# The softplus of a Mamba-style scan moved from VectorE and GpSimd to TensorE and ScalarE, spread over two rounds

### What is the reference?

```python
dbl = jnp.einsum('bkdl,kcd->bkcl', xs, x_proj_W)
dts, Bmat, Cmat = jnp.split(dbl, [R, R + N], axis=2)
delta = jax.nn.softplus(jnp.einsum('bkrl,kdr->bkdl', dts, dt_W) + dt_b[None, :, :, None])
A = -jnp.exp(A_logs).reshape(K, Di, N)
...
def step(h, inp):
    d, u, Bv, Cv = inp
    dA = jnp.exp(d[..., None] * A)
    h = h * dA + (d * u)[..., None] * Bv[:, :, None, :]
    return (h, jnp.einsum('bkdn,bkn->bkd', h, Cv))
```

### What does the change do?

Softplus is split as before into a large branch and a small one, but the minimum, the products and the sums are gone from DVE and POOL: PE adds the terms in PSUM (three and four matmuls with an identity or a constant), ACT takes over the exponential, one more Relu and the copy of delta to `st`. DVE makes d*u from PSUM. POOL takes half of the B product of `k` = 2 besides `k` = 3, and for that one more row of B is loaded. PE sums one `k` at a time (four tiles) in place of a pair, and does the last two sums of the round before, and the spread of B, ahead of its softplus work. The projections and the first half of softplus run three rounds ahead, the rest two. The loops over chunks are written out.

```diff
-                        src = bc_dram[p:p + 1].rearrange("o (k j) l -> o j k l", j=NJ)[:, j, NK - 1:, :]
-                        sp.dma_start(at[:, BL:CN + NK, :], src.to_broadcast([DG, NK + 1, CH])).then_inc(w, 16)
+                        src = bc_dram[p:p + 1].rearrange("o (k j) l -> o j k l", j=NJ)[:, j, NK - 2:, :]
+                        sp.dma_start(at[:, BL:CN + NK, :], src.to_broadcast([DG, NK + 2, CH])).then_inc(w, 16)
...
-                def sum_states(T, off, s):
-
-                    pe.wait_ge(p_s, done(PAIRS, T.t(off), s))
-                    if s < 2:
+                def sum_states(T, off, k):
+
+                    pe.wait_ge(p_s, done(PAIRS, T.t(off), 2 * k + 1))
+                    if k == 0:
                         pe.wait_ge(yev, done(1, T.t(off - 1)))
-                    for i in (0, 1):
-                        g = 2 * (s % 2) + i
-                        mm = pe.matmul(y_ps[g * DG:(g + 1) * DG, 0:CH], sum_n[:], prod[:, s % 4, i, :],
-                                       start=(s < 2), stop=(s >= PAIRS - 2), tile_position=(0, g * DG))
+                    for g in range(NG):
+                        mm = pe.matmul(y_ps[g * DG:(g + 1) * DG, 0:CH], sum_n[:],
+                                       prod[:, (2 * k + g // 2) % 4, g % 2, :],
+                                       start=(k == 0), stop=(k == NK - 1), tile_position=(0, g * DG))
                     mm.then_inc(y_mm, 1)
+
+                def prep_small(T, off):
+                    t = T.t(off)
+                    pe.wait_ge(dt_r, done(1, t))
+                    pe.wait_ge(dt_u, done(1, t - 1))
+                    pe.matmul(S, ident[:], da[:], start=True, stop=False)
+                    pe.matmul(S, ident[:], de[:], start=False, stop=False)
+                    pe.matmul(S, neg_ident[:], dq[:], start=False, stop=True).then_inc(dt_w, 1)
+
+                def prep_delta(T, off):
+                    pe.wait_ge(dt_ln, done(1, T.t(off)))
+                    pe.matmul(S, neg_log[:], ones[:, 0:1].to_broadcast([P, CH]), start=True, stop=False)
+                    pe.matmul(S, ident[:], dq[:], start=False, stop=False)
+                    pe.matmul(S, ident[:], dr[:], start=False, stop=False)
+                    pe.matmul(S, ident[:], da[:], start=False, stop=True).then_inc(dt_mm, 1)
 
                 def prep_z(T, off):
...
                 def body(T):
                     v, v1 = T.u * NC + T.c, (T.u + 1) * NC + T.c
                     spread_b(T, 0, 1)
-                    m_read(T)
-                    x_made(T)
-                    prep_z(T, 2)
-                    sum_states(T, -1, 6)
-                    sum_states(T, -1, 7)
+                    sum_states(T, -1, 2)
+                    sum_states(T, -1, 3)
                     spread_b(T, 0, 2)
-                    sum_states(T, 0, 0)
-                    prep_bc(T, 2)
-                    spread_b(T, 1, 0)
-                    sum_states(T, 0, 1)
-                    sum_states(T, 0, 2)
-                    if T.i == 2:
-                        conv(v1, T.c, (0, 1, 2), T)
-                    sum_states(T, 0, 3)
+                    prep_small(T, 2)
                     if T.i == 0:
                         pe.wait_ge(yev, done(1, T.t(-1)))
                         tail_mean(v, T.c, T)
+                    if T.i == 2:
+                        conv(v1, T.c, (0, 1, 2), T)
+                    sum_states(T, 0, 0)
+                    spread_b(T, 1, 0)
                     if T.i == 1:
                         tail_var(v, T)
                     if T.i == 2:
                         conv(v1, T.c, (3, 4, 5), T)
                     if T.i == 3:
                         tail_out(v, T)
-                    sum_states(T, 0, 4)
-                    sum_states(T, 0, 5)
+                    prep_delta(T, 2)
+                    sum_states(T, 0, 1)
+                    m_read(T)
+                    x_made(T)
+                    prep_z(T, 3)
+                    prep_bc(T, 3)
...
                 def prep_z(T, off):
                     t, q = T.t(off), T.q(off)
                     act.wait_ge(z_mm, done(1, t))
-                    act.wait_ge(dt_p, done(1, t - 1))
+                    act.wait_ge(dt_mm, done(1, t - 1))
                     act.activation(da[:], M, ACT.Abs, bias=col("dt_b", q)).then_inc(z_abs, 1)
-                    act.wait_ge(dt_q, done(1, t - 1))
-                    act.activation(dr[:], M, ACT.Identity, bias=dt_shift[:, q:q + 1]).then_inc(z_x, 1)
+                    act.activation(dr[:], M, ACT.Relu, bias=col("dt_b", q)).then_inc(z_x, 1)
                     act.wait_ge(z_abs, done(1, t))
-                    act.activation(E, da[:], ACT.Exp, scale=-1.0).then_inc(dt_e, 1)
+                    act.activation(de[:], da[:], ACT.Exp, scale=-1.0).then_inc(dt_e, 1)
 
                 def prep_over(T, off):
                     t = T.t(off)
                     act.wait_ge(dt_e, done(1, t))
-                    act.wait_ge(dt_d, done(1, t - 1))
-                    act.activation(dq[:], E, ACT.Relu, bias=neg_small[:]).then_inc(dt_over, 1)
+                    act.activation(dq[:], de[:], ACT.Relu, bias=neg_small[:]).then_inc(dt_over, 1)
+
+                def prep_far(T, off):
+                    t = T.t(off)
+                    act.wait_ge(dt_e, done(1, t))
+                    act.activation(da[:], da[:], ACT.Relu, bias=two_log_small[:], scale=2.0).then_inc(dt_r, 1)
+
+                def prep_near(T, off):
+                    act.wait_ge(dt_w, done(1, T.t(off)))
+                    act.activation(da[:], S, ACT.Exp, bias=log_small[:], scale=-0.5).then_inc(dt_s, 1)
 
                 def prep_ln(T, off):
+                    act.wait_ge(dt_w, done(1, T.t(off)))
+                    act.activation(dq[:], dq[:], ACT.Ln, bias=one_small[:]).then_inc(dt_ln, 1)
+
+                def prep_delta(T, off):
                     t = T.t(off)
-                    act.wait_ge(dt_min, done(1, t))
-                    act.activation(da[:], dw[:], ACT.Exp, scale=-0.5).then_inc(dt_w, 1)
-                    act.wait_ge(dt_over, done(1, t))
-                    act.activation(E, dq[:], ACT.Ln, bias=one_small[:]).then_inc(dt_ln, 1)
+                    act.wait_ge(dt_mm, done(1, t))
+                    if off == 2:
+                        act.wait_ge(w_store, 32 * t)
+                    elif off == 1:
+                        act.wait_ge(w_store, 32)
+                    act.copy(st[:, 0, :], S).then_inc(dt_d, 1)
 
                 def prep_bc(T, off):
                     act.wait_ge(bc_mm, done(1, T.t(off)))
-                    act.wait_ge(bb_mm, done(NK - 1, T.t(off - 2), NK - 2))
+                    if off == 2:
+                        act.wait_ge(bb_mm, done(NK - 1, T.t(0), NK - 2))
                     act.copy(bcs[:, T.par(off), :], m_ps[0:2 * N, 0:CH]).then_inc(bc_f, 1)
...
                 def body(T):
                     v0, v = T.u * NC, T.u * NC + T.c
                     decay(T, 0, 2)
-                    prep_z(T, 2)
+                    prep_bc(T, 2)
                     decay(T, 0, 3)
-                    prep_over(T, 2)
                     carry(T, 0)
                     if T.i == 1:
                         tail_sq(v0, T.c)
                     if T.i == 3:
                         tail_affine(v, T.c)
                     decay(T, 0, 4)
-                    prep_bc(T, 2)
                     decay(T, 0, 5)
                     carry(T, 1)
+                    prep_near(T, 2)
                     prep_ln(T, 2)
                     decay(T, 0, 6)
                     if T.i == 1:
-                        transpose_x(T.c)
+                        tail_rs(v)
+                    if T.i == 2:
+                        conv(v + NC, T.c)
                     decay(T, 0, 7)
                     carry(T, 2)
+                    prep_delta(T, 2)
+                    decay(T, 1, 0)
+                    prep_z(T, 3)
                     if T.i == 1:
-                        tail_rs(v)
-                    decay(T, 1, 0)
-                    if T.i == 2:
-                        conv(v + NC, T.c)
+                        transpose_x(T.c)
                     decay(T, 1, 1)
                     carry(T, 3)
+                    prep_over(T, 3)
+                    prep_far(T, 3)
+                    if T.i == 2:
+                        sigmoid(v + NC)
...
                 def product(T, s):
                     k, g = s // 2, 2 * (s % 2)
                     pool.wait_ge(h_s, done(PAIRS, T.t(), s))
-                    pool.wait_ge(y_mm, done(PAIRS, T.t(), s - 4))
+                    pool.wait_ge(y_mm, done(NK, T.t(), s // 2 - 2))
                     pool.tensor_tensor(prod[:, s % 4, :, :], state(k)[:, g:g + 2, :],
                                        wb[:, T.par(), CN + k:CN + k + 1, :].to_broadcast([P, 2, CH]), ALU.mult)\
                         .then_inc(p_s, 1)
 
-                def scan_input(T, half):
-                    k, g = NK - 1, 2 * half
```

(29 more changed lines are left out.)

### Where does the old version spend its time?

The page is one execution under the profiler, slowest core; times in us unless marked ns, Lnnn a source line. Parts: engine busy times, 40 slices in busy tenths (PEclk is TensorE's granted clock), DMA queues, the critical chain, the costliest instruction groups (busy, mean ns, idle before and its releaser), DMA issues. The chain is left out here.

```text
span 27421.7 us, 290943 instructions
## 1 busy us (share of the span) xinstructions
PE 21834.4 (80%) x55856; PEld 5999.8 (22%) x55856; DVE 23276.7 (85%) x15613; ACT 14845.8 (54%) x28754; POOL 20974.6 (76%) x12348
## 2 busy tenths in 40 slices
PE   9999999877777777777777777777777777777778
PEld 3444444311111111111111111111111111111113
DVE  4444444499999999999999999999999999999995
ACT  2222222366666666666666666666666666666665
POOL 0000000299999999999999999999999999999995
PEclk9999999877777777777767777777777777777778
DMA  0000000176766767667677676766767667676675
GB/s 17 21 18 14 14 14 15 47 152 150 151 150 150 151 150 151 151 150 151 150 151 150 150 152 149 151 151 150 151 149 151 151 150 151 150 151 150 151 151 134
DMA packets 1992044, 3400.92 MB, mean 124 GB/s; under 512 B 156984, under 2 KB 1981816, under 8 KB 1981952
## 3 DMA queue, kind: packets, MB, share of 16 engines
q1 hardware_dynamic: 1990656, 3386.61, 56.5%
HBM read 2842.64 MB, written 543.20 MB: 123 GB/s over the span
## 5 line engine op out<-in xcount | busy, mean ns | idle before, releaser
L1188 DVE TENSOR_TENSOR_SCAN hb<-ex,hb 128x898 f32<-128x898 f32 x7168 | 14304.8, 2017 | 2.9 <-issue 1.8
L1096 POOL TENSOR_TENSOR prod<-hb,wb 128x896 f32<-128x896 f32 x7168 | 13725.6, 1926 | 713.2 <-DVE hb L1188 477.0
L959 ACT ACTIVATE ex<-wb,A 128x448 f32<-128x448 f32 x14340 | 8557.9, 628 | 7318.0 <-DVE hb L1188 6767.0
L803 PE MATMUL y_ps<-prod,sum_n 128*32 128x448 f32 x28704 | 7894.7, 759 | 4321.8 <-POOL prod L1096 3700.3
L1196 DVE TENSOR_TENSOR hb<-wb,d_ps 128x1792 f32<-128x1792 f32 x2689 | 5388.3, 2004 | 356.9 <-DMA wb<-scratch_bc 178.6
L793 PE MATMUL d_ps<-bcs,sel_b 32*128 32x448 f32 x5378 | 3954.9, 826 | 958.9 <-DVE hb L1196 853.5
L547 POOL TENSOR_TENSOR xh<-xc,rs 128x448 f32<-128x448 f32 x112 | 142.5, 1294 | 5111.0 <-ACT rs L500 5111.0
L1106 POOL TENSOR_TENSOR hb<-wb 128x896 f32<-128x896 f32 x1792 | 3738.2, 2086 | 0.0
L803 PEld LDWEIGHTS y_ps<-prod,sum_n 128*32 128x32 f32 x28704 | 1058.7, 125 | 10088.9 <-POOL prod L1096 7268.7
L516 ACT ACTIVATE pex<-pp 112x448 f32<-112x448 f32 x1568 | 851.6, 543 | 3609.2 <-PE pp L384 3575.0
L584 DVE TENSOR_TENSOR acc<-acc,pex 112x448 f32<-112x448 f32 x1512 | 959.6, 635 | 2047.2 <-ACT pex L516 2037.2
(11 more groups left out here) (146 smaller groups left out, 17875.8 us busy)
## 6 DMA issues: line engine op xcount, KB each, us to landing
wb<-scratch_dl SPq DMA_DIRECT2D x3588, 448.0 KB, 7.5
wb<-scratch_bc SPq DMA_DIRECT2D x3588, 280.0 KB, 11.8
scratch_dl<-st SPq DMA_DIRECT2D x898, 448.0 KB, 2.7
scratch_bc<-bcs SPq DMA_DIRECT2D x898, 56.0 KB, 2.5
xc_pad<-scratch_xn SPq DMA_DIRECT2D x34, 841.0 KB, 17.5
xc_pad<-scratch_xn SPq DMA_DIRECT2D x34, 840.8 KB, 19.9
xg<-in_x SPq DMA_DIRECT2D x9, 3136.0 KB, 10.2
scratch_xn<-xnp SPq DMA_DIRECT2D x8, 3364.0 KB, 9.5
```

The costliest lines, as they stand in the source:

```text
L803: mm = pe.matmul(y_ps[g * DG:(g + 1) * DG, 0:CH], sum_n[:], prod[:, s % 4, i, :], start=(s < 2), stop=(s >= PAIRS - 2), tile_position=(0, ...
L959: ins = act.activation(ex[:, s % 2, 512 * i + 63 * (1 - i):512 * i + 63 * (1 - i) + CH], wb[:, T.par(off), DL + g, :], ACT.Exp, scale=A[:, ...
L1096: pool.tensor_tensor(prod[:, s % 4, :, :], state(k)[:, g:g + 2, :], wb[:, T.par(), CN + k:CN + k + 1, :].to_broadcast([P, 2, CH]), ALU.mult)\
L1188: dve.tensor_tensor_scan(o, a, o, 0.0, ALU.mult, ALU.add).then_inc(h_s, 1)
```

### How long did it take before?

| what | before |
|---|---|
| time, median of 3 runs (us) | 27427.68 (27388.51 to 27437.12) |
| time of the profiled execution (us) | 27423.58 |
| its span (us) | 27421.7 |
| busy over the span | PE 80%, DVE 85%, ACT 54%, POOL 76% |
| mean granted TensorE clock, share of full speed | 0.764 |
| one minimum of the small branch (DVE L1203) | 600 ns |
| the three softplus steps on POOL (L1112, L1122, L1127) | 1135, 1134, 1129 to 1133 ns |
| transfers into `wb`, issue to landing, medians | 7.5 us (d and d*u), 11.8 us (B and C) |

### What was expected?

DVE and POOL together were taken to bound the rounds. An ideal 1.3 to 1.6 us a round, less 0.1 to 0.3 for waits, became 1.3 us off each of 896 rounds: 26,250 us, range 25,800 to 27,000.

### Faster or slower?

The edit cost 2.1% of the run time.

The changed kernel takes 27,988.44 us (median; 27,980.33 to 28,011.69) against 27,426.18 us, a ratio of 1.0209 with a 95% interval of 1.0191 to 1.0227. It is slower by 562 us, 0.63 us in each of 896 rounds; 1.3 us a round of gain was forecast.

A forecast was written before the change was run, and what follows sets the result against it.

The forecast's parts named there:

- The work taken off DVE and POOL: DVE and POOL, per round: DVE about 1.6 us less, POOL 1.3 us less, leaving 21.8 us each.
- new waits: Whole round: 0.1 to 0.3 us a round taken off the ideal gain for added waiting.
- a late d*u: Transfers: d*u now leaves late in the round; no size of its own given.
- All of that lies on the path: DVE and POOL savings shorten the round: ideally 1.3 to 1.6 us, 1,165 to 1,430 us in 896 rounds.
- one more row: Transfers, already at a share of 0.70, carry an added row and must fit a shorter round; no time given.
- a raised clock: TensorE: added work should raise its granted clock from 0.71, so PE just keeps up at about 22.8 us a round.
- The seven new matmuls: TensorE: seven added matmuls at two times 1.035 us each, 14 us a round at most.
- the sum for the other side: TensorE bounds at an unchanged clock: 18.2 + 10 less 3, about 25.3 us a round, 28,500 us; slower given 0.09.

### Why was the prediction wrong?

A gain of 1,165 us at 26,250 us was forecast, and the kernel became 562 us slower.

- **The work taken off DVE and POOL: right.** It was reckoned that the minimum, the sum and half a product leave DVE, and a net 1.3 us leaves POOL, for 21.8 us a round each. In the trace of after they are busy 21.9 and 21.8 us.
- **What was left of it after new waits: the step that failed.** "I take off 0.1 to 0.3 us a round for new waits." One wait alone, DVE's for the reload from DRAM, grew from 0.38 to 2.89 us a round, 2.5 us. The prediction named a longer transfer and a late d*u, but did not lay the links end to end and compare the sum with the round that it forecast. "All of that lies on the path" held only down to the length of that loop.
- **The main cause.** DVE's first product with B for the next round waits for the reload of d, d*u, B and C from DRAM. Behind it stand the round's last scan and POOL's last product with C, and that product releases the next reload, as it frees the buffer. So one round can't be shorter than this loop. In the changed kernel the loop is 24.4 us in the median: reload 17.7, its landing to the product some 0.15, product with B 2.0, d*u 0.5, scan 2.0, product with C with its starts 2.0. The median round is 24.45 us, while the engines themselves need 21.9. In the kernel before, the same loop without d*u in it needed about 22.4 us (an estimate: reload 16.3, landing 0.15, and the 6.0 us that the other links took when d*u was moved out of them) under a round of 24.1, in which DVE was busy 23.4 us; it had slack. The change added 1.4 us of reload, some 1.3 of it for the extra row of B, and 0.5 us by putting d*u between product with B and last scan, and so turned 1.5 us less work into a slower round. With three rows of C left out of the reload and every engine's work the same, the reload took 14.1 us and the changed kernel 26,302 us: a shorter reload alone gives 1,686 us, more than the 562 us lost.
- **What d*u's late place did, and did not do.** Its store, too, must land before the next reload goes out, and the trace shows this path to be the second longest: in 695 of 828 rounds SyncE, with the store landed, still waited 0.62 us on average for POOL's product with C. Late d*u cost its own 0.5 us in the loop. Put still later, it costs far more: the kernel before, with nothing but its d*u moved behind the round's last product with C, took 29,932 us, 9.2% more, and there the store's landing was last, with 26.7 us from store to store in a round of the timeline.
- **The reload's length: not in the sum.** The prediction has the row only as "one more row" in a share of 0.70. In the kernel before, the row alone took the median reload from 16.3 to 17.5 us and cost 0.44%, since the loop there had slack. In the changed kernel, leaving it out together with POOL's product for it took the reload from 17.7 to 16.4 us and gave 676 us back, to 27,313 us, although DVE got 1 us a round more work.
- **TensorE: the outcome right, its sizes not.** It was to keep up, at a raised clock. The granted clock was 0.83 against 0.71, a half of the projection 591 ns against 1,035 (830 for the one from `xT`), PE busy 19.6 us of a round of 24.8. No run separates what raised the clock: more matmuls or their new order. The sums over the states took 4.6 us a round against 8.8, where 3 us of gain were reckoned. The seven new matmuls took 8.4 us a round; two times 1.035 us each would be 14.5, and the sum for the other side put them at 10 without a source (18.2 + 10 - 3 is also 25.2, not 25.3). That this way to the other side, a clock that stays low and 28,500 us, comes near the measured time is chance: the clock rose and the reload was the bound.
- **TensorE, one step on.** With d*u moved ahead of the product with B, the changed kernel took 27,608 us, and the wait for the reload fell to 0.7 us a round; but d*u then waited 1.56 us a round for delta, the end of the chain of ACT, four matmuls and ACT's copy. With the row and POOL's product for it left out as well it took 27,689 us: reload 0.05 us, delta 1.46 us a round. So moving d*u forward largely exchanged one wait for another.

The Trainium skill ("Perfetto Trace Analysis", section "Identifying the Most-Contended Engine") says to optimize first the engine with the highest occupancy. Here that is DVE; 1.54 us of its 23.4 a round were taken away and the kernel slowed by 2.09%. The next section of that page of the Trainium skill, "Optimization Strategy", says to find the gaps on that engine and what blocks them; the trace agrees, with one gap of 2.89 us a round at one instruction.

What the extra row and d*u's place each cost in time stays open: the 1.3 and 0.5 us are lengths in the loop, and each run that took one of them out brought another cost with it, 1.0 us of DVE's work or the wait for delta. Whether a place for d*u exists that avoids both waits was not tried.

### What carries over to other kernels?

Before a change that shortens the engines' work, look for loops that come back to the same wait within one round: start at a wait for a reload, follow what is done behind it until it releases the next reload, and add up the links. The sum bounds the round, whatever the engines' busy times say. Here it was some 22.4 us by that estimate, under a round of 24.1, so it could not be seen in the time, and the change both lowered the engines to 21.9 us and raised the loop to 24.4. An instruction moved into the loop counts in full, and so does a longer transfer. Size a group of transfers by the time from its first issue to its last landing, 17.7 us here, not by the median landing of one, 13.0. Where two paths end at one instruction, ask its queue which of the two it waited for last: the path that looks new need not be the one that binds.

### What did the runs show of the hardware?

A small store to DRAM takes nearly as long as a larger one: the 56 KB of B and C landed 2.6 us after issue, the 448 KB of d and d*u 2.7 us (medians of the changed kernel). The Trainium skill ("DMA: Bandwidth & Descriptors", section "Anatomy of one DMA — SWDGE (gpsimd) path") gives a fixed part of about 2.0 us for one transfer issued by GpSimd; here SyncE issued it, and the trace's 2.6 us is in that region.

The reload moved 4 x (448 + 336) = 3,136 KB in 17.7 us in the changed kernel, 177 KB per us; 2,912 KB took 16.3 us in the kernel before, 179 KB per us, and 2,464 KB took 14.1 us with three rows of C left out, 175 KB per us. At this nearly constant rate one row, 56 KB in each of four transfers, cost 1.3 us.
